# SyncE's order in an expert loop: each step's store ahead of its load, a phase's first loads behind the last stores

### What does this kernel compute?

```python
def _inl(ctrl, xs, vs, mu):
    a, b, g = jnp.split(ctrl, 3, axis=-1)
    v_next = jax.nn.sigmoid(a) * vs - jax.nn.softplus(b) * (xs - mu)
    x_next = xs + DT * jax.nn.sigmoid(g) * v_next
    return (x_next, v_next)
...
for _ in range(ITERS):                                  # ITERS = 2
    ctx = jnp.concatenate([integrated, v], axis=-1)
    shared_ctrl = _gelu(ctx @ shared_w1 + shared_b1) @ shared_w2 + shared_b2
    x_sh, v_sh = _inl(shared_ctrl, integrated, v, mu)
    sw = jax.nn.sigmoid(shared_weight)
    ...
    ctrl = _experts(ctx_e, flat_idx, expert_w1, expert_b1, expert_w2, expert_b2)   # top 2 of 8
    x_r, v_r = _inl(ctrl, x_e, v_e, mu)
    x_r = (x_r * flat_w).reshape(-1, K, d).sum(axis=1)
    v_r = (v_r * flat_w).reshape(-1, K, d).sum(axis=1)
    x_next = sw * x_sh + (1.0 - sw) * x_r
    v_next = sw * v_sh + (1.0 - sw) * v_r
    halt = jax.nn.sigmoid(_gelu(integrated @ halt_w1 + halt_b1) @ halt_w2 + halt_b2)
    integrated = integrated + halt * (x_next - integrated)
    v = v + halt * (v_next - v)
refined = _gelu(integrated @ refine_w1 + refine_b1) @ refine_w2 + refine_b2
out = xf + integration_weight * refined
```

### What was edited?

The store of a step is issued ahead of the step's load. The first loads of a phase move from step g-5 to the step in which the last store of the phase ahead is issued, behind it: groups 18, 19 and 20 all load at step 15 (they did at 13, 14 and 15), groups 32 to 34 at step 29 and groups 46 to 48 at step 43. All other loads keep their step.

```diff
+def load_step(g):
+
+    ended = max((v for v in EXP_G if GROUPS[v][1:3] != GROUPS[g][1:3] and v < g), default=-3)
+    return max(g - 5, ended + 2)
...
-            is_e = lambda g: 0 <= g < NG and GROUPS[g][0] == "E"
             for s in range(-1, NG + 2):
-                if is_e(s + 5):
-                    load_w1(s + 5)
-                    load_in(s + 5)
-                if is_e(s - 2):
+                if 0 <= s - 2 and GROUPS[s - 2][0] == "E":
                     store(s - 2)
+                for g in EXP_G:
+                    if load_step(g) == s:
+                        load_w1(g)
+                        load_in(g)
```

### Where does the old version spend its time?

One profiled execution on the slowest core, in us unless ns is written; L12 is line 12 of the kernel. 1 busy time (PEld: TensorE's weight loads), 2 busy tenths in 40 slices (PEclk: granted clock), 3 DMA queues, 4 the chain that ended last, 5 costly groups with the idle time before them and its releaser, 6 DMA issues.

```text
span 1221.9 us, 14000 instructions
## 1 busy us (share of the span) xinstructions
PE 856.2 (70%) x3906; PEld 585.9 (48%) x3906; DVE 672.1 (55%) x1536; ACT 565.4 (46%) x1036; POOL 498.5 (41%) x436
## 2 busy tenths in 40 slices
PE   3799897666887858898877337665357666778635
PEld 1466665443444435775765225443235443456323
DVE  5512122552667576557559328785446846777733
ACT  2743333443222217556553028755457555767602
POOL 3422200422444364304207745775543645334171
PEclk9999999777898988999998668877678978979877
DMA  9800000000000000000001135464437543634122
GB/s 354 372 1 1 1 0 0 1 0 1 1 1 0 1 0 1 1 1 0 0 6 51 45 77 142 150 169 132 145 117 239 147 133 96 192 98 125 50 71 63
DMA packets 71481, 91.10 MB, mean 75 GB/s; under 512 B 18688, under 2 KB 57600, under 8 KB 69376
## 3 DMA queue, kind: packets, MB, share of 16 engines
q1 hardware_dynamic: 61040, 64.79, 16.4%
q0 software_dynamic: 10240, 25.18, 6.9%
q10 hardware_dynamic: 144, 0.46, 0.2%
HBM read 44.26 MB, written 46.14 MB: 74 GB/s over the span
## 4 chain that ended last, share of the span: by engine, by line
PE 36%; DVE 18%; issue 18%; ACT 15%; another core or an unknown queue 8%; POOL 3%; DMA 1%; ACTq 0%; DVEq 0%; SPq 0%; POOLq 0%
PE PS L1424 3%; PE PS L1357 2%; PE PS L1317 2%; PE PS L1449 2%; PE PS L1309 2%; PE PS L1498 2%; PE PS L1346 2%; PE PS L1515 2%; ACT KEEP L1155 2%; PE PS L1618 2%; ACT KEEP L1207 1%; ACT L1182 1%; PE PS L1262 1%; DVE TEMP_R L771 1%
## 5 line engine op out<-in xcount | busy, mean ns | idle before, releaser
L550 POOL DMA_INDIRECT KEEP<-moved,small x128 | 128.9, 1007 | 161.3 <-issue 67.7
L540 POOL DMA_INDIRECT slots<-KEEP,small x128 | 131.8, 1029 | 85.2 <-issue 36.4
L1618 PE MATMUL PS<-KEEP,TEMP 128*64 128x128 f32 x480 | 78.1, 326 | 86.4 <-issue 39.7
L896 DVE COPY TEMP<-PS 128x256 f32<-128x256 f32 (+1 forms) x92 | 43.2, 477 | 160.6 <-remote 81.2
L1600 PE MATMUL PS<-TEMP,KEEP 128*128 x320 | 113.3, 496 | 15.1 <-ACT TEMP L1195 12.6
L1618 PEld LDWEIGHTS PS<-KEEP,TEMP 128*64 128x64 f32 x480 | 66.5, 166 | 107.7 <-issue 46.4
L1195 ACT ACTIVATE TEMP<-PS 128x512 f32<-128x512 f32 (+2 forms) x92 | 51.4, 561 | 116.7 <-DVE TEMP L896 77.3
L482 POOL TENSOR_TENSOR KEEP<-KEEP 128x1024 f32<-128x1024 f32 x32 | 61.7, 1950 | 65.2 <-PE PS L1449 62.4
L1600 PEld LDWEIGHTS PS<-TEMP,KEEP 128*128 128x128 f32 x320 | 65.9, 221 | 42.5 <-issue 27.7
L1498 PE MATMUL PS<-TEMP_R 128*128 128x512 f32 x288 | 75.5, 410 | 12.4 <-POOL TEMP_R L509 8.2
L771 DVE TENSOR_TENSOR TEMP_R<-KEEP,TEMP_R 128x512 fp32r<-128x512 f32 x64 | 62.3, 997 | 34.1 <-ACT KEEP L1155 33.7
(11 more groups left out here) (221 smaller groups left out, 1939.2 us busy)
## 6 DMA issues: line engine op xcount, KB each, us to landing
slots<-LX SPq DMA_DIRECT2D x14, 1024.0 KB, 24.8
moved<-LX SPq DMA_DIRECT2D x20, 512.0 KB
TEMP<-slots SPq DMA_DIRECT2D x20, 512.0 KB
TEMP<-experts SPq DMA_DIRECT2D x80, 64.5 KB
TEMP<-slots SPq DMA_DIRECT2D x20, 256.0 KB
moved<-LX SPq DMA_DIRECT2D x20, 256.0 KB
TEMP<-early SPq DMA_DIRECT2D x1, 2829.0 KB, 12.2
TEMP<-experts SPq DMA_DIRECT2D x80, 32.5 KB
```

The source lines that it names most:

```text
L540: pool.indirect_dma_start(dst, bass.IndirectOffsetOnAxis(ap=pos[:, h, 2 * m + k:2 * m + k + 1], axis=0), src, None).then_inc(SC[h], 16)
L550: pool.indirect_dma_start(G[:, n % 4, k, 0:w], None, src, bass.IndirectOffsetOnAxis(ap=pos[:, h, 2 * m + k:2 * m + k + 1], axis=0))\
L1618: last = pe.matmul(PS[0:EHID, bank, part], W1[:, e % 4, j, 1 + EHID * a:1 + EHID * (a + 1)], xTs[:, x % 2, a, part], start=a == 0, stop=a ...
```

### What were the times without the change?

| | before |
|---|---|
| median of 3 runs | 1218.31 us (1217.31 to 1228.61) |
| profiled execution | 1223.69 us, span 1221.9 us |
| PE (TensorE) busy | 856.2 us (70%) |
| DVE (VectorE) busy | 672.1 us (55%) |
| ACT (ScalarE) busy | 565.4 us (46%) |
| POOL (GpSimd) busy | 498.5 us (41%) |

### What did the forecast say?

The last 500 us were taken as a ring of in-order engines over 56 groups. Seam delays of 33.5 us, less a third, plus a microsecond or two for later loads, gave about 22 us: 1240 us, range 1220 to 1262.

### What happened to the run time?

Slower: a run takes 1.5% more time than it did.

| | before | after |
|---|---|---|
| median | 1219.72 us (1211.16 to 1228.61, 10 runs) | 1238.41 us (1229.73 to 1245.96, 10 runs) |
| ratio to before, 95% interval | | 1.0148 (1.0104 to 1.0192) |
| profiled execution | 1223.69 us, span 1221.9 us | 1232.23 us, span 1230.4 us |
| PE busy | 856.2 us (70%) | 847.6 us (69%) |
| DVE busy | 672.1 us (55%) | 672.0 us (55%) |

The kernel became 18.7 us slower (1238.41 - 1219.72), 1240 had been forecast. The work is the same, and the added time is idle time.

What follows compares the result with a forecast made beforehand.

Steps and rivals of the forecast that it cites:

- The stores gain nothing by going first: At the phase ends, nothing the last stores release looks starved; going first gains about nothing, perhaps 1 or 2 us.
- Each seam's delay as a sum in series: At the three seams, the first load waits behind store and weights, so TensorE's turn comes 12.7, 9.8 and 11.0 us later.
- the term of the four weight issues: On SyncE's queue between last store and slot load: issues starting 0.9 us after the store and lasting 1.9 us.
- A third of the stalls taken off: Of the 33.5 us summed over the three seams, a third should vanish, leaving about 22 us in all.
- The reason given for that third: Part of the seam delay should vanish in VectorE's 67.1 us of idle time, nine waits that no engine explains.
- A microsecond or two from later loads within the phases: Within a phase, each load stands behind one more wait for VectorE, adding a microsecond or two.
- The way to the other side: Unexplained waits absorb nearly all delay, earlier stores and gathers end it near 1215 us; no own chance, within 1% had 0.24.

### Why was the prediction right, and which step of it was not?

The main cause of the 18.7 us, shown: in the kernel before, TensorE turned the first group of a phase 6.4, 3.4 and 4.6 us before VectorE had ended the last group of the phase ahead, and the change issues the slot load of that first group only behind the store of that last one. TensorE idled 13.49, 10.17 and 11.43 us at the three seams (the steps at which one phase follows on another), its products are in a fixed order, and VectorE stood idle behind it for 9.36, 10.92 and 11.53 us. In another series of runs (on chip 10) the kernel before took 1206.48 us. With only these seam loads moved it became 1237.24 us there (ratio 1.0225, 1.0133 to 1.0317), and with only the order of store and load swapped within each step 1207.75 us (1.0013, 0.9971 to 1.0055). In a third series (on chip 4), with the seam loads of the change issued one store earlier, the stalls were 3.06, 3.70 and 4.33 us, and no loss was left that 10 runs can show (1221.54 us against 1219.36, 1.0013, 0.9967 to 1.0059).

- The stores gain nothing by going first: right. The swap within a step alone left the time where it was. In the kernel before, the last stores of the three phases were issued at 800.25, 925.39 and 1055.91 us, 0.03 us after VectorE had ended their data and 0.8 to 2.2 us after the load ahead of them had been issued: they waited for the data and not for that load.
- Each seam's delay as a sum in series (last store, four weight issues, slot load, and 3.4 us from the load's issue to the turn) against the old time of the turn: right in size. Delays of 12.7, 9.8 and 11.0 us were forecast, 33.5 us in all, and stalls of 13.49, 10.17 and 11.43 us were measured, 35.1 us; of the first, 0.93 us had been there before. The term that came out too short is the last one: 3.5 us at the first seam and 3.9 to 4.0 at the others, whose loads have twice the bytes (512 KB for 256 KB), while the time of the first had been used for all three. The Trainium skill, page "DMA: Bandwidth & Descriptors", section "Anatomy of one DMA — SWDGE (gpsimd) path", fits about 2.0 us plus the bytes at 436 GB/s to transfers that GpSimd issues; carried over to these sizes, an estimate by it is 2.6 and 3.2 us. This case's loads, which SyncE issues, took 3.5 and 3.9 to 4.0 us up to the turn, so the measurement decides. With the weights issued at their old step the stalls were 11.10, 8.69 and 9.50 us in one run on chip 4, 1.5 to 2.4 us shorter, which fits the term of the four weight issues.
- A third of the stalls taken off, for about 22 us in all: the size was right, 18.7 us by the medians, with an interval of about 13 to 23 us. (Two thirds of 33.5 us and the microsecond or two for later loads make 23 to 24 us; only with the small gain from the stores taken off is it 22.) But the share is not a steady one: the kernel with only the seam loads moved lost 30.8 us of 34.7 us of stall, with an interval of about 16 to 38 us. By the traces the phases behind the stalls grew by 33% of them in the pair of before and after, by 70% between two kernels on chip 4, and by 87% between four on chip 10.
- The reason given for that third is the step that the runs don't bear out. The delay was to vanish in VectorE's waits that no engine explains. From before to after these did shrink, from 67.1 to 50.8 us. On chip 10 they grew: 33.6 us in the kernel with only the order swapped, 42.9 with only the third seam moved, 47.8 with the first two and 51.9 with all three. On chip 4 they stayed: 46.9 us with 11.1 us of stalls and 47.6 us with 29.3. Between two kernels without such stalls, before (67.1 us) and the one with only the order swapped (33.6), they differ by more than the third that they were to take up (about 11 us). So they can't be taken as its measure, and as far as these runs show it was luck that the third came out near. What the traces do show of the relief is a part of it: at the first seam VectorE still had earlier groups to do and worked until 797.1 us, while TensorE idled from 790.1 us on, so that TensorE's 13.49 us became 9.36 us there. At the other two seams VectorE idled at least as long as TensorE. What gives back the rest within the phases stays open, and it wasn't tried.
- That phases 1 and 2 absorb their delay, as the traces of before and after alone suggest (phase 2 no longer than before, phase 1 by 4.8 us only), is not borne out: with only the first two seams moved the kernel took 1220.78 us against 1206.48 (1.0131, 1.0031 to 1.0232), and on that chip phases 1 and 2 were 8.8 and 10.9 us longer behind a moved seam, phase 3 10.3 us.
- A microsecond or two from later loads within the phases: not resolved. The swap alone measured 1.3 us more, with an interval of about 5 us to either side.
- The way to the other side, that unexplained waits absorb nearly all of the delay and the kernel ends at about 1215 us, did not happen: 1238.41 us.

### What carries over to other kernels?

In an in-order DMA queue, ask of each load what it stands behind, and when its consumer is due: a load behind a store inherits the wait for the data of that store. At a seam between phases the first loads of the new phase are due before the last results of the old one exist, so they belong ahead of the last stores, even where they hold those up for a moment; one store further up was enough here. And one trace of each kernel can't say where a difference of 1 to 2% lies: here the same phase, behind a seam that no kernel had moved, differed by up to 6 us between traces of one chip and by up to 9 us across all. Take the marks of a phase from several traces, and compare those of one chip.

### What did the runs show of the hardware beyond the forecast?

TensorE's granted clock fell in the second and the third stall and came back a few microseconds after it. At the second it was 1.00 from 918 to 924 us, 0.65 in the stall (925 to 935), 0.59 from 935 to 939 and 1.00 from 939 to 944. At the first seam it was low already ahead of the stall (0.56 from 780 to 790 us), 0.50 in it, 0.62 from 804 to 810 and 1.00 from 810 to 816. Windows of the kernel after at the third seam (window, its length in us, PE busy, PE clock as a share of 2.4 GHz, DMA share, GB/s):

```profile
1056.00:1066.00 10.00, 0.00 (x0) 0.59 0.46 122
1066.00:1070.00 4.00, 3.73 (x12) 0.50 0.91 275
1070.00:1076.00 6.00, 6.00 (x33) 0.88 0.59 177
```

In the first 4 us after the stall the granted clock was 0.50, which is the lower level of 1.2 GHz, and the turn took 1.94 us; before, in the same place, it was 1.00 and the turn took 1.06 us, as the window of the kernel before shows (us, then PE, PEld, DVE, ACT and POOL busy, PE clock, DMA share, GB/s):

```profile
1051.00:1056.00 5.00, 4.99 (x32) 3.55 (x31) 4.42 (x8) 4.00 (x5) 0.00 (x0) 1.00 0.97 252
```

Behind the turn comes the control product, which took 2.77 us against 1.46 us before:

```profile
1051.28 1.06 PE L1268 MATMUL PS<-WL,TEMP 128*128 128x128 f32 x8
1052.18 1.46 PE L1589 MATMUL PS<-WL,KEEP 128*128 128x385 f32 x4
1053.66 1.96 PE L1618 MATMUL PS<-KEEP,TEMP 128*64 128x128 f32 x16
```

From the start of the turn to the start of the hidden product (L1618) it is 2.38 us before, and 4.43 us after (1066.27 to 1070.70). So this stall cost about 2 us beyond its idle time.
